# Three broadcast multiplications of a language-model tower, split by sequence on VectorE

## The chip, the cores and the metric

The kernel runs on one core of one Trainium2 chip. The metric is the device time of one execution in microseconds, the median of three runs. Engines are named as in the profile: PE is TensorE, DVE is VectorE, ACT is ScalarE, POOL is GpSimd, SP is SyncE.

## The reference

There are 64 sequences of 128 tokens. Each goes through three stages, and the kernel must give the last `h`:

```python
h = tok_ref(x, ...)                          # spectrum features, 2-layer MLP, width 64
h = h + attn_ref(layernorm(h), ...)          # chunked state-space mixer, 4 heads, width 256
h = h + ffn_ref(layernorm(h), ...)           # 8 experts, hidden 256, the best 2 per token

def layernorm(x):                            # no gain, no offset
    return (x - mean(x)) / sqrt(var(x) + 1e-5)

# end of attn_ref
y = y * silu(z)
y = y * rsqrt(mean(y * y) + 1e-05) * norm_w
return y @ out_proj_w.T
```

## The kernel before

The sequences are worked in 16 groups of 4 (`GB` = 4). Tokens lie on the 128 partitions, so a scalar that belongs to a token of one sequence is one value per partition, and a group has four columns of such scalars. The tile `h` holds for every group and sequence two versions of width 64: the value itself (index 0) and the value with its mean taken off (index 1). Layer normalisation is then a product of version 1 and a reciprocal root.

Each engine has an instruction stream of its own, written by hand, and semaphores tie them. There are two parts. In the first, a step `k` runs `step` on all engines: token features and MLP for the group k-1 to k-3, the normalised tokens of group k-4 (`udup`, line 814, two copies side by side but for a last column that is constant), and their transposes. In the second, `lstep` works at step k on the mixer of group m = k, the rest of the mixer of group o = k-1, the experts of group f = k-2 and the output of group r = k-3. Steps 4 to 15 of the second part are a loop on the chip (12 turns); the others are written out. So there is no scheduler: the order of an engine is that of the code.

The names that matter, in the order of VectorE's second part: `u2T` (line 960, a cast of the experts' transposed input), `prod` (line 917), `score`, `dec` (line 931 the exponents), the gating from `top` to `comb` (lines 975 to 1006), `hid` (line 907), `yvar` (line 1022), `dec` again (line 942, `mix`, four sequences), and between `mix(2)` and `mix(3)` the residual sum: `hadd` (line 1032) is the projected mixer output in PSUM bank 0 times `yrstd`, and line 1036 adds it to `h`. Behind it come `ssq`, `var` (lines 1043, 1045), and `u2` (line 1052), the experts' input, which waits for `rstd3` from GpSimd; then `res` (line 1059) and the two halves of `yg` (line 953). TensorE transposes `u2` (line 1219) first in the next step.

GpSimd does in each step, among others, `dec` plus a diagonal (`skip`, line 526, four times), the square `hsq` (line 559), the power `rstd3` (line 564), and then the sums of `prod` (line 534, two) and `acc` (line 542). In the first part it does `wsc` (line 485), `csq` (line 494) and two powers.

Three places of TensorE wait for the bank 0 to be read. They name `hadd_ready`, the end of line 1032:

```python
                        if live(o):
                            pe.wait_ge(hadd_ready, o + 1)
```

Of the kernel before, what the change touches and what calls it, by code (L numbers as in the profile page):

```python
# [26 lines left out]
ALU = mybir.AluOpType  # L27
# [4 lines left out]
D, HID = 64, 128  # L32
# [5 lines left out]
GB = 4  # L38
# [39 lines left out]
def build(nc, inp, out):  # L78
    with ExitStack() as ctx:
        def sb(name, shape, dt=F32):  # L80
            return ctx.enter_context(nc.sbuf_tensor(name, shape, dt))

        def sem(name):
            return ctx.enter_context(nc.semaphore(name))

        bank = [ctx.enter_context(nc.psum_tensor(f"bank{i}", [128, 512], F32)) for i in range(8)]
# [53 lines left out]
        h = sb("h", [128, NG, GB, 2, D])  # L140
# [16 lines left out]
        rstd2 = sb("rstd2", [128, 2, GB])  # L157
        udup = sb("udup", [128, 2, GB, 2, D])
# [15 lines left out]
        ysum = sb("ysum", [128, GT])  # L174
        yvar = sb("yvar", [128, GB])
        yrstd = sb("yrstd", [128, GB])
        hadd = sb("hadd", [128, GB, 2, D])
        hsq2 = sb("hsq2", [128, GB, D])
        ssq3 = sb("ssq3", [128, GB])
        var3 = sb("var3", [128, GB])  # L180
        rstd3 = sb("rstd3", [128, GB])
        u2 = sb("u2", [128, GB, 2, D])
# [64 lines left out]
        u_ready = sem("u_ready")  # L247
# [33 lines left out]
        yvar_ready = sem("yvar_ready")  # L281
        yrstd_ready = sem("yrstd_ready")
        o_ps = sem("o_ps")
        hadd_ready = sem("hadd_ready")
        h2_ready = sem("h2_ready")
        hsq2_ready = sem("hsq2_ready")
        ssq3_ready = sem("ssq3_ready")
# [2 lines left out]
        u2_ready = sem("u2_ready")  # L290
# [415 lines left out]
        def _(dve):  # L706
# [88 lines left out]
            def step(k, slot):  # L795
                f, b, c, d, q, e = k - 1, k - 2, k - 3, k - 4, k - 5, k - 6
                fs, bs, cs_, ds_ = (slot - 1) % 2, slot, (slot - 1) % 2, slot
                if live(b):
                    dve.wait_ge(rstd1_ready, b + 1)
                    if after(b, 2):  # L800
                        dve.wait_ge(hnT_ps, b - 1)
                    dve.tensor_tensor(hn[:, bs], bank[bs][:, :].rearrange("p (b c) -> p b c", b=GB),
                                      rstd1[:, bs, :, None].to_broadcast([128, GB, HID]),
                                      ALU.mult).then_inc(hn_ready, 1)
                if live(c):
                    dve.wait_ge(h1_ps, c + 1)
                    dve.tensor_tensor(h[:, c], bank[4][:, :].rearrange("p (b i d) -> p b i d", b=GB, i=2),
                                      b2x[:, None, :, :].to_broadcast([128, GB, 2, D]), ALU.add) \
                       .then_inc(h1_ready, 1)
                if live(d):  # L810
                    dve.wait_ge(rstd2_ready, d + 1)
                    if after(d, 2):
                        dve.wait_ge(uT_ps, d - 1)
                    dve.tensor_tensor(udup[:, ds_, :, :, 0:D - 1],
                                      h[:, d, :, 1, None, 0:D - 1].to_broadcast([128, GB, 2, D - 1]),
                                      rstd2[:, ds_, :, None, None].to_broadcast([128, GB, 2, D - 1]),
                                      ALU.mult).then_inc(u_ready, 1)
                if live(f):
                    dve.wait_ge(ssq1_ready, f + 1)
                    dve.tensor_scalar(var1[:, fs], ssq1[:, fs], 1.0 / HID, LN_EPS, ALU.mult, ALU.add) \  # L820
                       .then_inc(var1_ready, 1)
                if live(q):
                    uT = bank[5][:, :].rearrange("p (b t) -> p b t", b=GB)
                    dve.wait_ge(uhi_ready, 2 * q + 1)
                    dve.tensor_tensor(ut_parts[D:128, bass.ts(q, GB), PAD:PAD + T], uT[D:128],
                                      ut_pair[D:128, bass.ts(q, GB), PAD + 1:PAD + T + 1], ALU.subtract) \
                       .then_inc(ulo_ready, 1)
                if live(e):
                    dve.wait_ge(dt_ps, e + 1)
                    dve.tensor_scalar(dt[:, bass.ts(e, GB * NH)], bank[6][:, 0:GB * NH], 1.0 / WSCALE, None,  # L830
                                      ALU.mult).then_inc(dt_copied, 1)
                if live(c):
                    dve.wait_ge(csq_ready, c + 1)
                    dve.tensor_reduce(ssq2[:, cs_], csq[:, cs_], AX.X, ALU.add).then_inc(ssq2_ready, 1)
                    dve.wait_ge(ssq2_ready, c + 1)
                    dve.tensor_scalar(var2[:, cs_], ssq2[:, cs_], 1.0 / D, LN_EPS, ALU.mult, ALU.add) \
                       .then_inc(var2_ready, 1)
                if isinstance(k, int) and k < NCH - 1:
                    coefficients(k + 1)
                if at(k, 1):  # L840
                    input_weights()
                if isinstance(k, int) and 2 <= k < 2 + KW:
                    conv_weights(k - 2)
# [55 lines left out]
            def lstep(k, slot):  # L899
                m, o, f, r = k, k - 1, k - 2, k - 3  # L900
# [72 lines left out]
                if live(f):  # L973
                    for b in range(GB):
                        ins = dve.max(top[:, b, :], score[:, b, :])
# [5 lines left out]
                    for b in range(GB):  # L981
                        ins = dve.max_index(topi[:, b, :], top[:, b, :], score[:, b, :])  # L982
# [46 lines left out]
                if live(o):  # L1029
                    dve.wait_ge(o_ps, o + 1)  # L1030
                    dve.wait_ge(yrstd_ready, o + 1)
                    dve.tensor_tensor(hadd[:, :, :, :], bank[0][:, :].rearrange("p (b i d) -> p b i d", b=GB, i=2),
                                      yrstd[:, :, None, None].to_broadcast([128, GB, 2, D]),
                                      ALU.mult).then_inc(hadd_ready, 1)
                    dve.wait_ge(hadd_ready, o + 1)
                    dve.tensor_tensor(h[:, o], h[:, o], hadd[:, :, :, :], ALU.add).then_inc(h2_ready, 1)
                mix(3)
                if at(k, 0):
                    soft_middle(1)
# [8 lines left out]
                if live(o):  # L1048
                    dve.wait_ge(rstd3_ready, o + 1)
                    if after(o, 1):  # L1050
                        dve.wait_ge(u2T_ps, o)
                    dve.tensor_tensor(u2[:, :, :, :], h[:, o, :, 1, None, :].to_broadcast([128, GB, 2, D]),  # L1052
                                      rstd3[:, :, None, None].to_broadcast([128, GB, 2, D]),
                                      ALU.mult).then_inc(u2_ready, 1)
                if live(r):
                    dve.wait_ge(out_ps, r + 1)
                    if after(r, 1):
# [10 lines left out]
        def _(pe):  # L1068
# [82 lines left out]
            def lstep(k, slot):  # L1151
                m, o, f, r = k, k - 1, k - 2, k - 3

                def project_x(i):

                    if i == 0 and after(m, 4):
                        pe.wait_ge(res_ready, m - 3)
                    elif i == 0 and after(m, 2):
                        pe.wait_ge(hadd_ready, m - 1)
                    elif i == 0 and after(m, 1):  # L1160
                        pe.wait_ge(bc_ready, 2 * m)
                    if i == 1 and live(o):
                        pe.wait_ge(yg_ready, 2 * o + 1)
                    for j in range(2):
                        seq = m * GB + (2 * i + j)
                        for n, (u, c0, w_) in enumerate(conv_parts):
                            ins = pe.matmul(bank[2 * i][:, j * DI:(j + 1) * DI], u[:, seq, c0:c0 + T],  # L1167
                                            w_[:, 0:DI], start=(n == 0), stop=(n == len(conv_parts) - 1))
                    ins.then_inc(x_ps, 1)
# [67 lines left out]
                for n in range(NQ // 2):  # L1237
# [12 lines left out]
                    if n == 1 and live(f):  # L1250

                        pe.wait_ge(gate, 7 * f + 7)
                        for j in range(GB):
                            ins = pe.transpose(bank[1][0:E, j * T:(j + 1) * T], comb[:, j, :], ident[:, :])
# [35 lines left out]
                    if n == 6 and live(r):  # L1290

                        if at(k, L_STEPS - 1):
                            parts = [prod[:, p, :] for p in range(NP)]
                            pe.wait_ge(prod_ready, NP * NG)
                        else:
                            parts = [acc[:, :]]
                            pe.wait_ge(acc_sum, (NP - 1) * (r + 1))
                        if live(o):
                            pe.wait_ge(hadd_ready, o + 1)
                        elif after(r, 1):  # L1300
                            pe.wait_ge(res_ready, r)
                        for j in range(GB):
                            for n_, part in enumerate(parts):
                                ins = pe.matmul(bank[0][:, j * D:(j + 1) * D], part[:, j * T:(j + 1) * T],  # L1304
                                                pairs[:, :], start=(n_ == 0), stop=(n_ == len(parts) - 1))
                        ins.then_inc(out_ps, 1)
# [54 lines left out]
```

## Time and profile before

| | us |
|---|---|
| time, median of 3 runs | 635.63 (632.92 to 636.61) |
| span of the profiled execution | 630.3 |
| median time less that span | 5.3 |
| PE busy | 541.5 (86%) |
| DVE busy | 514.9 (82%) |
| ACT busy | 337.3 (54%) |
| POOL busy | 302.9 (48%) |

The profiled execution has no time of its own beside the span, so the median is set against it. The span runs from the first to the last instruction; busy time is the time with an instruction of that engine under way. An instruction's duration in the trace includes what it waits for inside the engine, and rows of one engine may overlap by some hundredths of a microsecond, as a next instruction starts before the last has ended.

### The profile page before, as it was taken

What the parts mean: (1) busy time and instruction counts of PE and PEld (TensorE: products, weight loads), DVE (VectorE), ACT (ScalarE), POOL (GpSimd) and SP (SyncE); (2) the same over time, 40 slices, a digit from 0 to 9 for tenths busy, and PEclk for the clock granted to TensorE, in tenths of its full rate; (3) what the DMA queues carried; (4) which work ended last, traced back from release to release, by engine and by line L of the source; (5) the groups of instructions that cost most, each with busy time, mean ns of one, the idle gap of its engine ahead of it and who ended that gap; (6) DMA issues with size and microseconds to landing.
All of it is one profiled execution on the core that took longest, in us unless ns stands there. A gap on an engine that the chain in (4) does not pass through costs nothing.

```text
span 630.3 us, 12309 instructions
## 1 busy us (share of the span) xinstructions
PE 541.5 (86%) x3426; PEld 299.0 (47%) x3426; DVE 514.9 (82%) x1409; ACT 337.3 (54%) x606; POOL 302.9 (48%) x273
## 2 busy tenths in 40 slices
PE   0367776667999999999999999999999999997987
PEld 0145555445554545454545454554545454543424
DVE  1689988778798989898989888888989898989462
ACT  0356778754647464656554555465564646463332
POOL 2967875335162636353635344352626263536220
PEclk9998888667999999999999999999999999999999
DMA  5500000111042231404040404041413223120312
GB/s 116 116 1 2 0 2 2 71 68 67 24 117 58 87 76 68 114 31 134 8 134 8 134 8 134 9 133 27 118 48 100 66 76 98 45 68 9 69 38 56
DMA packets 28559, 40.01 MB, mean 63 GB/s; under 512 B 16691, under 2 KB 17654, under 8 KB 26358
## 3 DMA queue, kind: packets, MB, share of 16 engines
q1 hardware_dynamic: 21846, 37.86, 21.9%
q10 hardware_dynamic: 6688, 1.83, 1.8%
q8 instruction: 13, 0.21, 0.1%
q14 instruction: 12, 0.10, 0.1%
HBM read 37.20 MB, written 2.49 MB: 63 GB/s over the span
## 4 chain that ended last, share of the span: by engine, by line
PE 56%; DVE 18%; issue 12%; POOL 6%; ACT 4%; DVEq 1%; DMA 1%; SPq 0%; POOLq 0%; ACTq 0%
PE bank L1211 17%; PE bank L1197 13%; PE bank L1287 5%; PE bank L1320 4%; PE bank L1304 3%; PE bank L1266 2%; PE bank L1277 2%; DVE dec L931 2%; POOL inv L472 2%; PE bank L1167 2%; DVE u2T L960 2%; DVE hid L907 2%; DVE prod L917 2%; DVE topi L982 2%; PE bank L1219 1%
## 5 line engine op out<-in xcount | busy, mean ns | idle before, releaser
L637 ACT ACTIVATE hid<-bank,eb 128x512 f32<-128x512 f32 x176 | 115.2, 682 | 95.5 <-PE bank L1197 95.1
L1211 PE MATMUL bank<-hid,ew 128*64 128x512 f32 x512 | 136.5, 616 | 1.2 <-ACT hid L637 1.0
L1197 PE MATMUL bank<-u2T,ew_hi 128*128 128x512 f16 x256 | 97.7, 382 | 6.8 <-DVE hid L907 5.3
L526 POOL TENSOR_TENSOR dec<-dec,dskip_eye 128x512 f32<-128x512 f32 x64 | 80.5, 1270 | 37.6 <-DVE dec L942 37.6
L1197 PE MATMUL bank<-u2T,ew_lo 128*128 128x512 f16 x256 | 97.0, 379 | 0.0
L907 DVE TENSOR_SCALAR hid<-bank,eb 128x512 f32<-128x512 f32 x80 | 59.7, 747 | 33.7 <-PE bank L1197 33.7
L931 DVE SCALAR_TENSOR_TENSOR dec<-csb,cs,mask 128x128 f32<-128x128 f32 x256 | 82.1, 388 | 4.5 <-DVE score L968 4.2
L553 POOL TENSOR_TENSOR yrstd<-yvar,mhalf 128x4 f32<-128x4 f32 x16 | 16.3, 1018 | 129.3 <-DVE yvar L1022 129.3
L942 DVE SCALAR_TENSOR_TENSOR dec<-dec,dt,bank 128x128 f32<-128x128 f32 x256 | 69.8, 340 | 3.6 <-ACT dec L658 2.0
L1197 PEld LDWEIGHTS bank<-u2T,ew_hi 128*128 128x128 f16 x256 | 25.7, 100 | 68.2 <-ACT hid L637 37.7
L1211 PEld LDWEIGHTS bank<-hid,ew 128*64 128x64 f32 x512 | 28.8, 135 | 57.9 <-issue 46.9
L917 DVE SCALAR_TENSOR_TENSOR prod<-bank,eb,share 128x512 f32<-128x512 f32 x64 | 47.4, 744 | 8.1 <-DMA share<-share_dram 5.3
L645 ACT ACTIVATE xs<-bank 128x512 f32<-128x512 f32 x32 | 19.1, 598 | 62.8 <-PE bank L1167 62.8
L1320 PE MATMUL bank<-dec,xs 128*64 128x128 f32 x512 | 36.8, 289 | 9.2 <-POOL dec L526 9.2
L534 POOL TENSOR_TENSOR prod<-prod 128x512 f32<-128x512 f32 x30 | 42.9, 1430 | 1.4
L1167 PE MATMUL bank<-wc_hi,ut_parts 128*128 128x256 f16 x256 | 42.6, 290 | 0.0
L1320 PEld LDWEIGHTS bank<-dec,xs 128*64 128x64 f32 x512 | 34.4, 145 | 16.0 <-issue 9.0
L542 POOL TENSOR_TENSOR acc<-prod 128x512 f32<-128x512 f32 x15 | 19.0, 1268 | 43.8 <-DVE prod L917 43.8
L658 ACT ACTIVATE dec<-dec 128x512 f32<-128x512 f32 x64 | 35.0, 618 | 0.2
L1287 PE MATMUL bank<-wo,yg 128*128 128x128 f32 x256 | 34.1, 289 | 0.0
L1052 DVE TENSOR_TENSOR u<-h,rstd 128x512 f32<-128x512 f32 x16 | 25.5, 1593 | 9.2 <-POOL rstd L564 9.2
L1084 PE MATMUL bank<-wsc,shift_sb 97*128 97x512 f32 x32 | 22.3, 784 | 12.2 <-POOL wsc L485 11.9
(177 smaller groups left out, 1055.2 us busy)
## 6 DMA issues: line engine op xcount, KB each, us to landing
csb<-cs_dram SPq DMA_DIRECT2D x16, 1024.0 KB, 5.6
share<-share_dram SPq DMA_DIRECT2D x32, 512.0 KB, 5.9
out_tower<-res SPq DMA_DIRECT2D x16, 128.0 KB, 2.0
dec<-in_ew1T ACTq DMA_DIRECT2D x2, 512.0 KB, 9.1
prod<-in_convT SPq DMA_DIRECT2D x1, 768.0 KB, 12.5
ew<-in_ew2T ACTq DMA_DIRECT2D x1, 512.0 KB, 14.9
csb<-in_winT SPq DMA_DIRECT2D x2, 161.0 KB, 6.9
csb<-in_winT SPq DMA_DIRECT2D x1, 322.0 KB, 10.8
```

The costliest lines, as they stand in the source:

```text
L526: pool.tensor_tensor(dec[:, b], dec[:, b], dskip_eye[:, :, :], ALU.add).then_inc(skip_ready, 1)
L534: pool.tensor_tensor(prod[:, 0, :], prod[:, 0, :], prod[:, p, :], ALU.add) \
L637: act.activation(hid[:, q % 4, :], bank[4 + q % 2][:, :], ACT.Relu, bias=eb1[:, half(q):half(q) + 1]) \
L907: dve.tensor_scalar(hid[:, q % 4, :], bank[4 + q % 2][:, :], eb1[:, half(q):half(q) + 1], 0.0, ALU.add, ALU.max).then_inc(hid_dve, 1)
L917: dve.scalar_tensor_tensor(prod[:, p, :], down_bank(f + 2, p)[:, :], eb2[:, p:p + 1], share[:, p, :], ALU.add, ALU.mult).then_inc(prod_rea ...
L931: ins = dve.scalar_tensor_tensor(dec[:, b, i, :], csb[:, col, :], cs[:, bass.ds(m * (GB * NH) + col, 1)], mask[:, :], ALU.subtract, ALU.min)
L942: ins = dve.scalar_tensor_tensor(dec[:, b, i, :], dec[:, b, i, :], dt[:, bass.ds(m * (GB * NH) + (b * NH + i), 1)], bank[1][:, b * T:(b + ...
L1167: ins = pe.matmul(bank[2 * i][:, j * DI:(j + 1) * DI], u[:, seq, c0:c0 + T], w_[:, 0:DI], start=(n == 0), stop=(n == len(conv_parts) - 1))
L1197: ins = pe.matmul(bank[4 + q % 2][:, :], w_[:, half(q) * 128:(half(q) + 1) * 128], u2T[:, :], start=(n == 0), stop=(n == 1))
L1211: pe.matmul(down_bank(k, p)[e * D:(e + 1) * D, :], ew2[:, half(q), :], hid[:, q % 4, :], start=(j == 0), stop=(j == 1)).then_inc(down_done, 1)
L1287: ins = pe.matmul(bank[0][:, j * 2 * D:(j + 1) * 2 * D], yg[:, i, j * T:(j + 1) * T], wo[:, i].rearrange("p i d -> p (i d)"), start=(i == ...
L1320: ins = pe.matmul(bank[2 + i][hh * HD:(hh + 1) * HD, j * T:(j + 1) * T], xs[:, slot, j, 2 * i + hh, :], dec[:, j, 2 * i + hh, :], start=Tr ...
```

## The change

Three `tensor_tensor` instructions work on a whole group of four sequences and read the scalar as a tensor that is broadcast along the row. Each becomes four instructions, one per sequence, that take the scalar as a per-partition operand: `udup` and `u2` become `tensor_scalar`, and the pair of `hadd` and the sum becomes `scalar_tensor_tensor` with multiply and add, straight from PSUM into `h`. The tile `hadd` and its semaphore are gone (their declarations are left out below), and TensorE's waits name `h2_ready`, which comes after the last of the four.

```diff
@@ -811,10 +809,11 @@
                     dve.wait_ge(rstd2_ready, d + 1)
                     if after(d, 2):
                         dve.wait_ge(uT_ps, d - 1)
-                    dve.tensor_tensor(udup[:, ds_, :, :, 0:D - 1],
-                                      h[:, d, :, 1, None, 0:D - 1].to_broadcast([128, GB, 2, D - 1]),
-                                      rstd2[:, ds_, :, None, None].to_broadcast([128, GB, 2, D - 1]),
-                                      ALU.mult).then_inc(u_ready, 1)
+                    for b in range(GB):
+                        ins = dve.tensor_scalar(udup[:, ds_, b, :, 0:D - 1],
+                                                h[:, d, b, 1, None, 0:D - 1].to_broadcast([128, 2, D - 1]),
+                                                rstd2[:, ds_, b:b + 1], None, ALU.mult)
+                    ins.then_inc(u_ready, 1)
                 if live(f):
                     dve.wait_ge(ssq1_ready, f + 1)
                     dve.tensor_scalar(var1[:, fs], ssq1[:, fs], 1.0 / HID, LN_EPS, ALU.mult, ALU.add) \
@@ -1029,11 +1028,11 @@
                 if live(o):
                     dve.wait_ge(o_ps, o + 1)
                     dve.wait_ge(yrstd_ready, o + 1)
-                    dve.tensor_tensor(hadd[:, :, :, :], bank[0][:, :].rearrange("p (b i d) -> p b i d", b=GB, i=2),
-                                      yrstd[:, :, None, None].to_broadcast([128, GB, 2, D]),
-                                      ALU.mult).then_inc(hadd_ready, 1)
-                    dve.wait_ge(hadd_ready, o + 1)
-                    dve.tensor_tensor(h[:, o], h[:, o], hadd[:, :, :, :], ALU.add).then_inc(h2_ready, 1)
+                    for b in range(GB):
+                        hb = h[:, o, b].rearrange("p i d -> p (i d)")
+                        ins = dve.scalar_tensor_tensor(hb, bank[0][:, b * 2 * D:(b + 1) * 2 * D], yrstd[:, b:b + 1],
+                                                       hb, ALU.mult, ALU.add)
+                    ins.then_inc(h2_ready, 1)
                 mix(3)
                 if at(k, 0):
                     soft_middle(1)
@@ -1049,9 +1048,10 @@
                     dve.wait_ge(rstd3_ready, o + 1)
                     if after(o, 1):
                         dve.wait_ge(u2T_ps, o)
-                    dve.tensor_tensor(u2[:, :, :, :], h[:, o, :, 1, None, :].to_broadcast([128, GB, 2, D]),
-                                      rstd3[:, :, None, None].to_broadcast([128, GB, 2, D]),
-                                      ALU.mult).then_inc(u2_ready, 1)
+                    for b in range(GB):
+                        ins = dve.tensor_scalar(u2[:, b], h[:, o, b, 1, None, :].to_broadcast([128, 2, D]),
+                                                rstd3[:, b:b + 1], None, ALU.mult)
+                    ins.then_inc(u2_ready, 1)
                 if live(r):
                     dve.wait_ge(out_ps, r + 1)
                     if after(r, 1):
@@ -1156,7 +1156,7 @@
                     if i == 0 and after(m, 4):
                         pe.wait_ge(res_ready, m - 3)
                     elif i == 0 and after(m, 2):
-                        pe.wait_ge(hadd_ready, m - 1)
+                        pe.wait_ge(h2_ready, m - 1)
                     elif i == 0 and after(m, 1):
                         pe.wait_ge(bc_ready, 2 * m)
                     if i == 1 and live(o):
@@ -1296,7 +1296,7 @@
                             parts = [acc[:, :]]
                             pe.wait_ge(acc_sum, (NP - 1) * (r + 1))
                         if live(o):
-                            pe.wait_ge(hadd_ready, o + 1)
+                            pe.wait_ge(h2_ready, o + 1)
                         elif after(r, 1):
                             pe.wait_ge(res_ready, r)
                         for j in range(GB):
```

What stands on VectorE around the residual sum in step 3 of the second part, before (`decay_ready` is ScalarE's exponential, `o_ps` the projection in PSUM):

```order
L942 SCALAR_TENSOR_TENSOR dec<-dec,dt,bank 128x128 [waits decay_ready]
L942 SCALAR_TENSOR_TENSOR dec<-dec,dt,bank 128x128 x3
L1032 TENSOR_TENSOR hadd<-bank,yrstd 128x512 [waits yrstd_ready,o_ps]
L1036 TENSOR_TENSOR h<-h,hadd 128x512 [waits hadd_ready]
L942 SCALAR_TENSOR_TENSOR dec<-dec,dt,bank 128x128 [waits decay_ready]
L942 SCALAR_TENSOR_TENSOR dec<-dec,dt,bank 128x128 x3
```

And now:

```order
L941 SCALAR_TENSOR_TENSOR dec<-dec,dt,bank 128x128 [waits decay_ready]
L941 SCALAR_TENSOR_TENSOR dec<-dec,dt,bank 128x128 x3
L1033 SCALAR_TENSOR_TENSOR h<-bank,yrstd,h 128x128 [waits yrstd_ready,o_ps]
L1033 SCALAR_TENSOR_TENSOR h<-bank,yrstd,h 128x128 x3
L941 SCALAR_TENSOR_TENSOR dec<-dec,dt,bank 128x128 [waits decay_ready]
L941 SCALAR_TENSOR_TENSOR dec<-dec,dt,bank 128x128 x3
```

Two instructions of 512 columns, the second of which waits for the first, have become four of 128 that don't wait for each other. In the loop the order is the same, with one address instruction (`ISA`) ahead of each of the four, where there was one ahead of line 1036.

The end of the same step on VectorE, from the variance to the first instruction of the next step, before:

```order
L1045 TENSOR_SCALAR var<-ssq 128x4 [waits ssq3_ready]
L917 SCALAR_TENSOR_TENSOR prod<-bank,eb,share 128x512 [waits share_loaded,down_done]
L1052 TENSOR_TENSOR u<-h,rstd 128x512 [waits u2T_ps,rstd3_ready]
L1059 TENSOR_TENSOR res<-bank,h 128x256 [waits out_ps]
L953 TENSOR_TENSOR yg<-bank,zs 128x512 [waits o_ps,zs_ready,y_ps]
L953 TENSOR_TENSOR yg<-bank,zs 128x512 [waits zs_ready,y_ps]
L960 CAST u2T<-bank 128x512 [waits hid_ps]
```

And now:

```order
L1044 TENSOR_SCALAR var<-ssq 128x4 [waits ssq3_ready]
L916 SCALAR_TENSOR_TENSOR prod<-bank,eb,share 128x512 [waits share_loaded,down_done]
L1052 TENSOR_SCALAR u<-h,rstd 128x128 [waits u2T_ps,rstd3_ready]
L1052 TENSOR_SCALAR u<-h,rstd 128x128 x3
L1059 TENSOR_TENSOR res<-bank,h 128x256 [waits out_ps]
L952 TENSOR_TENSOR yg<-bank,zs 128x512 [waits o_ps,zs_ready,y_ps]
L952 TENSOR_TENSOR yg<-bank,zs 128x512 [waits zs_ready,y_ps]
L959 CAST u2T<-bank 128x512 [waits hid_ps]
```

The one `u` has become four; the semaphore wait for `rstd3` stands on the first, and nothing else has moved. `udup` in the first part changes in the same way, at the same place.

## Rows read from the trace of the kernel before

**Rows 1.** Top of the page, and its chain by engine.

```profile
span 630.3 us, 12309 instructions
...
PE 56%; DVE 18%; issue 12%; POOL 6%; ACT 4%; DVEq 1%; DMA 1%; SPq 0%; POOLq 0%; ACTq 0%
```

**Rows 2.** Busy time by stretch: start:end, length, then busy (instructions) of each engine.

```profile
31.00:87.00 56.00, 42.02 (x268) 30.13 (x266) 51.91 (x101) 37.59 (x129) 43.03 (x45) 0.94 0.00 1
...
225.30:553.80 328.50, 316.40 (x2048) 166.67 (x2046) 289.81 (x815) 183.25 (x276) 154.70 (x133) 1.00 0.28 75
```

**Rows 3.** Chain that ended last, one turn of the loop: start, us, what.

```profile
361.03 1.04 PE bank L1304 x8
...
366.67 0.60 PE bank L1219 x4
...
367.40 0.70 DVE u2T L960
...
375.95 0.20 DVE comb L1006
...
376.20 0.60 PE bank L1254 x4
...
396.52 0.60 PE bank L1219 x4
```

**Rows 4.** VectorE in order of time, same turn: start, us, engine, line, instruction.

```profile
358.46 0.68 DVE L1032 TENSOR_TENSOR hadd<-bank,yrstd 128x512 f32<-128x512 f32 x1
...
360.36 1.11 DVE L942 SCALAR_TENSOR_TENSOR dec<-dec,dt,bank 128x128 f32<-128x128 f32 x4
...
364.09 1.64 DVE L1052 TENSOR_TENSOR u<-h,rstd 128x512 f32<-128x512 f32 x1 [0.59 <-POOL rstd L564]
365.65 0.41 DVE L1059 TENSOR_TENSOR res<-bank,h 128x256 f32<-128x256 f32 x1
365.99 1.41 DVE L953 TENSOR_TENSOR yg<-bank,zs 128x512 f32<-128x512 f32 x2
367.40 0.69 DVE L960 CAST u2T<-bank 128x512 f16<-128x512 f32 x1
```

**Rows 5.** GpSimd: same turn in order of time; then the page's group of line 526.

```profile
363.91 2.95 POOL L534 TENSOR_TENSOR prod<-prod 128x512 f32<-128x512 f32 x2
...
L526 POOL TENSOR_TENSOR dec<-dec,dskip_eye 128x512 f32<-128x512 f32 x64 | 80.5, 1270 | 37.6 <-DVE dec L942 37.6
```

**Rows 6.** VectorE groups over the whole span: busy us, mean ns of one.

```profile
L720 DVE TENSOR_SCALAR w1c<-w1x,rowsum 97x128 f32<-97x128 f32 x1 | 0.3, 286 | 0.0
...
L868 DVE TENSOR_SCALAR csT<-share 128x128 f32<-128x128 f32 x2 | 0.4, 216 | 0.0
```

**Rows 7.** Line 1052 alone: shortest, median and longest duration, ns.

```profile
L1052 DVE TENSOR_TENSOR u<-h,rstd x16: 693/1641/1759, 156.5 to 598.3; 128x512 f32<-128x512 f32 x16
```

**Rows 8.** Order of time near 17 us.

```profile
16.50 1.04 POOL L485 TENSOR_TENSOR wsc<-w1c,coef 97x512 f32<-97x512 f32 x1 [1.21 <-DVE coef L742]
...
16.89 0.69 DVE L751 TENSOR_SCALAR w2x<-w2x,rowsum 128x64 f32<-128x64 f32 x1
```

**Rows 9.** Order of time, one step of the first loop.

```profile
73.42 1.04 POOL L485 TENSOR_TENSOR wsc<-w1c,coef 97x512 f32<-97x512 f32 x1
...
73.60 1.40 DVE L814 TENSOR_TENSOR udup<-h,rstd 128x504 f32<-128x504 f32 x1
...
74.42 1.05 POOL L494 TENSOR_TENSOR csq<-h 128x256 f32 x1
...
74.92 0.57 DVE L820 TENSOR_SCALAR var<-ssq 128x4 f32<-128x4 f32 x1
...
75.52 0.70 DVE L825 TENSOR_TENSOR ut_parts<-bank,ut_pair 64x512 f32 x1
```

**Rows 10.** Chain that ended last, second step of the second part.

```profile
150.72 0.61 DVE hadd L1032
...
153.00 1.04 DVE dec L942 x4
```

More of the change, by code:

```diff
@@ L176, in build @@
         yrstd = sb("yrstd", [128, GB])
-        hadd = sb("hadd", [128, GB, 2, D])
         hsq2 = sb("hsq2", [128, GB, D])
@@ L283, in build @@
         o_ps = sem("o_ps")
-        hadd_ready = sem("hadd_ready")
         h2_ready = sem("h2_ready")
```

## The prediction

> **What bounds the kernel now.** I read the page's chain by engine first [rows 1]: TensorE holds 56% of the chain that ended last, VectorE 18%. The windows then say where [rows 2]. In the long loop (225.3 to 553.8) TensorE is busy 316.4 of 328.5 us and VectorE 289.8; in the first part (31 to 87) VectorE is busy 51.9 of 56.0 and TensorE 42.0. So the first part is VectorE's, and the loop looks like TensorE's. The chain in one turn of the loop is finer than that [rows 3]. From the transposes at 366.67 to the same point at 396.52 a turn takes 29.85 us. TensorE has the chain from 376.20 to the end of the turn, without a break. From 367.40 (the cast of `u2T`) to 376.15 (the end of `comb`) VectorE has it: TensorE's transpose of `comb` waits for that. So a microsecond of VectorE work is worth a microsecond only where it moves the start of the `u2T` cast or lies behind it. The changed instructions of the loop lie ahead of it, in TensorE's stretch, and the question is how they move the cast.
>
> How tight is that place? VectorE goes from `u` at 364.09 to `res`, the two `yg` and the cast without a gap [rows 4]. The second `yg` needs the last matmul of the stretch, which ends at about 366.67 where the chain's transposes begin [rows 3], and 365.99 plus half of 1.41 is 366.70. So making VectorE earlier gains less than 0.1 us a turn, while making it later costs the whole of the delay.
>
> **The change, part by part.**
>
> *Residual sum (line 1032 with 1036).* Out go a PSUM product and an SBUF sum, 358.46 to the next instruction at 360.36, 1.90 us [rows 4]. In come four `scalar_tensor_tensor` of 128x128 with one operand in PSUM, one in SBUF and a per-partition scalar, the shape of line 942, of which four take 1.11 us [rows 4] and hold the engine about 1.03 (the next starts before the last has ended, by 0.08: `u` at 364.09 plus 1.64 is 365.73, `res` starts at 365.65). So VectorE is 0.87 us earlier from there on, and with it the square, the variance, the reciprocal root and GpSimd's `prod` sums. It is worth nothing by itself in the loop, by the paragraph above. TensorE now waits for `h2_ready` in place of `hadd_ready` before it writes bank 0. That comes at 358.46 + 1.11 = 359.6 in place of 359.14, and the first user (line 1304) starts at 361.03 [rows 3]: 1.4 us of cover, cost nothing. Without that cover it would be 0.4 us a turn.
>
> *Experts' input (line 1052).* One `tensor_tensor` of 128x512 becomes four `tensor_scalar` of 128x128, all in SBUF. No row shows the new form in this place, so first its own price. Line 720 is a `tensor_scalar` of 97x128 by a per-partition scalar and took 286 ns; line 868, the same length by a constant, 216 [rows 6]. Less the 0.08 of overlap a further one costs 0.21, four cost 0.29 + 3 x 0.21 = 0.92. The old form takes 0.69 when nothing disturbs it [rows 7]. So the work by itself gets dearer by 0.2 us. What decides is that in the loop it takes 1.64. It starts at 364.09, just behind GpSimd's `prod` sums at 363.91. Two of those need 2 x 1.27 alone and here take 2.95, 0.41 more [rows 5]. That reads as taking turns: `prod` sum 1 runs to 365.18, `u` really starts at 365.73 - 0.69 = 365.04, sum 2 waits until 363.91 + 2.95 - 1.27 = 365.59. Each lets go 0.14 before its row ends.
>
> Do the new pieces take turns as well? Near 17 us a `tensor_scalar` of only 128x64 by a per-partition scalar took 0.69 while GpSimd was inside `wsc` [rows 8]; it ended when `wsc` did. So this form waits. And behind `udup` the engine's next `tensor_scalar` (line 820, 128x4, 74.92) took 0.57, because GpSimd's `csq`, asked for at 74.42 while `udup` ran, was served first [rows 9]. A GpSimd instruction that is waiting gets in between two VectorE instructions. The new form offers it three such places. Worked on the turn shown, with 0.87 taken off everywhere: sum 1 from 363.04 to 364.31; piece 1 from 364.17, lets go at 364.32; sum 2 from there to 365.59, lets go at 365.45; pieces 2 to 4 from 365.45; `res` at 365.45 + 3 x 0.21 = 366.08 where it stood at 365.65. **+0.42 us a turn**, all of it on the cast's start. Queued behind it are `res`, both `yg`, the cast and the gating up to `comb`, and TensorE waits for the last. The loop has 12 turns: +5.0. The two steps written out ahead of it have the same order: +0.5 each, +1.0. The last such step meets a long wait for TensorE: 0. Bounds: nothing (the pieces run together, 0.92 from 364.17 leaves the second `yg` on TensorE) and +0.6 a turn.
>
> The Trainium skill says the same of the port from the other side (SBUF — State Buffer, Who interferes with whom): a `tensor_scalar` in a two-port mode and GpSimd exclude each other for a whole instruction, and the one that issues first has it. The rows agree as far as they go: 1.64 for 0.69. Another of its rules speaks against the change by itself (VectorE: DVE Perf Modes, The TRN2 errata): a fixed cost is paid once per instruction, so large tiles are better. By the rule alone `u` would be dearer only by the 0.2 of the sum above; by the row it is 0.2 and a turn of GpSimd's.
>
> *Normalised tokens (line 814).* The same exchange, 128x504 to four of 128x126, in the part that VectorE bounds. In the step shown [rows 9]: `wsc` lets go at 74.32; piece 1, lets go at 74.47; `csq`, half of a 128x512 and so 0.64, to 75.11, lets go at 74.97; pieces 2 to 4 end their hold at 75.60. The variance then finds the port free and takes 0.20: line 825 starts at 75.80, not 75.52, +0.28. Seven steps look like this (54 to 87 us): +2.0. The earlier ones are held by GpSimd's powers, the later by ScalarE: 0. Bounds: -2.5 (no exclusion) and +4.
>
> *Between the parts.* In the second step of the second part the chain runs through the residual sum, 150.72 to 153.00 [rows 10]. 2.28 becomes 1.03. What follows also waits for GpSimd's additions of 1.27 each, so I take -1.0 of the 1.25.
>
> **Sum.** 2.0 - 1.0 + 1.0 + 5.0 = +7.0 us on a span of 630.3, so 637.3. The median shown, 635.63, stands 5.3 above the span of the profiled execution, which I leave as it is: **642.6 us**.
>
> **Rivals.**
> 1. *GpSimd doesn't get in between* (the pieces hold the port, or are asked for ahead). For it: the pieces are only about 0.2 apart and sum 2 asks 0.17 after sum 1 has let go, so the order is close. Against it: line 820 in rows 9. Loop 0, the two steps ahead of it -1.0, between the parts -1.0, first part +2.0: 635.6, no change. Chance 0.2.
> 2. *The new form doesn't touch GpSimd at all*, one element per cycle through one port, and the change is faster. For it: 286 ns for 128 elements is also what one element per cycle would give, since line 942's kind takes 1.11 for four. Against it: 216 at line 868, and rows 8. Then `u` costs 1.03 with no wait, the loop gains at most 0.08 a turn (-1.0), `udup` goes from 1.32 to 1.03 and frees `csq` (-0.35 in seven steps, -2.5), between the parts -1.0, ahead of the loop -1.2: -5.7, 629.9. It decides from the first `udup` behind a running `wsc`. Chance 0.25, with other ways of gaining from three fewer operand streams.
> 3. *The added addressing.* In the loop every piece has an address instruction of its own. Line 931 has these too, and they hide behind the instruction ahead; if they did not, some 0.1 us each, eight a turn, with half of them ahead of the cast: +5 on top. Chance inside the slower case, 0.05.
>
> **How the numbers follow.** A measurement of this kernel tells about 0.5% (3.2 us) from no change. My forecast has 0.55 with rival 3, and its own range is 638.8 to 646. Slower 0.55, within 0.5% 0.2, faster 0.25. The range that leaves no more than 2 in 10 out reaches over rival 1 into rival 2: 629.5 to 646.
>
> **What would show it.** Right: the turn of the loop is 30.3 us instead of 29.85; of the four pieces of `u` the first and one other are over 1 us, the others under 0.3; the two `prod` sums take less than 2.95 together; `hadd`'s 1.90 is 1.03. Wrong: pieces of `u` all near 0.29 or 0.34 behind a running `prod` sum (rival 1 or 2), a turn of 29.8, or a first part (31 to 87) that gets shorter.

## The result, and the profile after

| | before | after |
|---|---|---|
| time, median of 13 runs each on the same chip | 634.97 us | 638.36 us |
| ratio | | 1.0073, 95% interval 1.0052 to 1.0094 |
| span of the profiled execution | 630.3 us | 634.9 us |

The medians differ by 3.4 us; the forecast was 7.0. The ratio, which is close to that of the means (634.8 and 639.3), says 4.6 us, with 3.3 to 6.0 for its interval. The two differ because the 13 times of after lie in two groups with nothing between them, seven from 635.9 to 638.4 and six from 641.0 to 642.1, while those of before all lie from 632.7 to 636.7. The profiled execution of after took 636.99 us and so is one of the seven. Its time is 2.1 more than its span, and the other runs show 1.8 to 2.3. So the 5.3 between median and span of before was mostly one quick execution, not launch time, and comparisons below go by medians, by ratios or by distances inside a trace.

The top of the page after and its chain by engine, for [rows 1]:

```profile
span 634.9 us, 12521 instructions
...
PE 51%; DVE 18%; issue 14%; POOL 8%; ACT 4%; DMA 2%; DVEq 1%; SPq 1%; POOLq 0%; ACTq 0%
```

The same two windows as [rows 2] (start:end, length, then busy time and instructions of PE, PE weight loads, VectorE, ScalarE, GpSimd):

```profile
31.00:87.00 56.00, 45.92 (x268) 33.08 (x267) 51.19 (x125) 36.87 (x128) 39.85 (x44) 0.88 0.00 1
...
225.30:553.80 328.50, 317.09 (x2047) 166.58 (x2046) 291.80 (x870) 183.21 (x275) 151.29 (x133) 1.00 0.28 75
```

GpSimd's chain share went from 6 to 8%, and in the loop the busy times of TensorE and VectorE moved by 0.7 and 2.0 us of 328.5. The chain of one turn after, for [rows 3]:

```profile
370.92 0.60 PE bank L1219 x4
...
380.37 0.20 DVE comb L1005
380.61 0.60 PE bank L1254 x4
...
400.94 0.60 PE bank L1219 x4
401.73 0.69 DVE u2T L959
```

From one `u2T` cast to the next (371.88 to 401.73) is 29.85 us, as before. Over eleven turns, cast to cast, the mean is 29.89 for 29.84, so the loop lost about 0.5 us in all and not 5.0. VectorE and GpSimd in that turn, in order of time, for [rows 4, 5]; line 1052 is shown as two narrow windows give it, so that its pieces separate:

```profile
362.87 1.12 DVE L1033 SCALAR_TENSOR_TENSOR h<-bank,yrstd,h 128x128 f32 x4
363.91 1.11 DVE L941 SCALAR_TENSOR_TENSOR dec<-dec,dt,bank 128x128 f32<-128x128 f32 x4
...
367.46 2.69 POOL L532 TENSOR_TENSOR prod<-prod 128x512 f32<-128x512 f32 x2
...
367.64 1.18 DVE L1052 TENSOR_SCALAR u<-h,rstd 128x128 f32 x1 [0.59 <-POOL rstd L562]
...
368.94 1.49 DVE L1052 TENSOR_SCALAR u<-h,rstd 128x128 f32 x2
370.35 0.41 DVE L1059 TENSOR_TENSOR res<-bank,h 128x256 f32<-128x256 f32 x1
370.68 1.27 DVE L952 TENSOR_TENSOR yg<-bank,zs 128x512 f32<-128x512 f32 x2
```

The residual sum is 1.04 long (before 1.90, -0.86). From the start of `u` to `res` it is 2.71 (before 1.56, +1.15). The first piece takes 1.18 behind `prod` sum 1, the second is short, the third is long again (the last two together 1.49): GpSimd's sum 2 has gone in between pieces 2 and 3. Net `res` is 0.29 later against `mix(2)`. But from `res` to the cast it is 1.53 where it was 1.75 [rows 4], so only 0.07 reaches the cast.

The largest loss sits elsewhere, 3.5 us at the last `udup`, 113 us in. There, before:

```profile
112.17 1.89 ACT L612 ACTIVATE ew_hi<-dec 128x2048 f16<-128x2048 f32 x1
...
112.65 1.01 POOL L505 TENSOR_TENSOR rstd<-var,mhalf 128x4 f32<-128x4 f32 x1 [1.55 <-DVE var L836]
113.69 0.69 DVE L814 TENSOR_TENSOR udup<-h,rstd 128x504 f32<-128x504 f32 x1 [0.93 <-POOL rstd L505]
114.14 4.16 POOL L516 TENSOR_TENSOR ew_lo<-dec,ew_hi 128x2048 f16<-128x2048 f32 x1 [0.48 <-ACT ew_hi L612]
```

and after:

```profile
111.44 1.89 ACT L610 ACTIVATE ew_hi<-dec 128x2048 f16<-128x2048 f32 x1
...
112.54 1.01 POOL L503 TENSOR_TENSOR rstd<-var,mhalf 128x4 f32<-128x4 f32 x1 [2.14 <-DVE var L835]
113.51 4.06 POOL L514 TENSOR_TENSOR ew_lo<-dec,ew_hi 128x2048 f16<-128x2048 f32 x1
113.58 4.66 DVE L813 TENSOR_SCALAR udup<-h,rstd 128x126 f32<-128x126 f32 x4 [0.93 <-POOL rstd L503]
```

GpSimd's subtraction `ew_lo` (a split of the experts' weights, once per run, 4 us) needs ScalarE's `ew_hi` and stands behind the last `rstd` in GpSimd's order. Before, `rstd` ended at 113.66 and `ew_hi` at 114.06, so GpSimd had to wait and `udup` went first. After, `ew_hi` is done at 113.33 and `rstd` at 113.55. The subtraction starts 0.07 ahead of `udup`, and `udup` takes 4.66, 4.0 more than before. VectorE's next instruction starts 4.69 behind the start of the last `udup`, before 1.02. The first `u2T` cast comes 48.74 us behind that start, before 45.22.

One step of the first loop after, for [rows 9]:

```profile
73.92 1.04 POOL L483 TENSOR_TENSOR wsc<-w1c,coef 97x512 f32<-97x512 f32 x1
74.10 1.90 DVE L813 TENSOR_SCALAR udup<-h,rstd 128x126 f32 x4
...
75.92 0.16 DVE L819 TENSOR_SCALAR var<-ssq 128x4 f32<-128x4 f32 x1
76.11 0.70 DVE L824 TENSOR_TENSOR ut_parts<-bank,ut_pair 64x512 f32 x1
```

`udup` to line 824 is 2.01, before 1.92 [rows 9]: +0.09, with the shape that was forecast (`csq` inside `udup`, and the variance at its bare 0.16).

### The profile page after: what moved, and what is told of

The parts are those of the page before. It is cut to its first block, busy times and chain, and to the rows that moved or that the text cites. A ratio compares the mean times of both kernels' runs of the same rounds, so it can differ in the third digit from the quotient of the medians.

```text
span 634.9 us, 12521 instructions
## 1 busy us (share of the span) xinstructions
PE 546.5 (86%) x3426; PEld 301.7 (48%) x3426; DVE 523.8 (83%) x1537; ACT 337.5 (53%) x606; POOL 293.1 (46%) x273
## 4 chain that ended last, share of the span: by engine, by line
PE 51%; DVE 18%; issue 14%; POOL 8%; ACT 4%; DMA 2%; DVEq 1%; SPq 1%; POOLq 0%; ACTq 0%
PE bank L1211 15%; PE bank L1197 12%; PE bank L1287 4%; PE bank L1320 4%; PE bank L1304 3%; PE bank L1266 2%; PE bank L1277 2%; DVE dec L930 2%; POOL inv L470 2%; POOL dec L524 2%; PE bank L1167 2%; DVE prod L916 2%; DVE hid L906 2%; DVE u2T L959 2%; POOL wsc L483 2%
## 5 line engine op out<-in xcount | busy, mean ns | idle before, releaser
L1052 DVE TENSOR_SCALAR u<-h,rstd 128x128 f32 (+1 forms) x64 | 42.6, 725 | 9.2 <-POOL rstd L562 9.2
L532 POOL TENSOR_TENSOR prod<-prod 128x512 f32<-128x512 f32 x30 | 38.9, 1296 | 1.4
```

Source lines behind the costliest of these rows:

```text
L1052: ins = dve.tensor_scalar(u2[:, b], h[:, o, b, 1, None, :].to_broadcast([128, 2, D]), rstd3[:, b:b + 1], None, ALU.mult)
```

## The experiments

Each run is timed against the kernel before on the same chip; ratios are to it, with 95% intervals.

**One part at a time.** The kernel before with one of the three exchanges.

The first has the four `scalar_tensor_tensor` and `h2_ready` for `hadd_ready` throughout:

```diff
-                    dve.tensor_tensor(hadd[:, :, :, :], bank[0][:, :].rearrange("p (b i d) -> p b i d", b=GB, i=2),
...
+                    for b in range(GB):
+                        hb = h[:, o, b].rearrange("p i d -> p (i d)")
+                        ins = dve.scalar_tensor_tensor(hb, bank[0][:, b * 2 * D:(b + 1) * 2 * D], yrstd[:, b:b + 1],
+                                                       hb, ALU.mult, ALU.add)
```

The second and the third have one of these:

```diff
+                        ins = dve.tensor_scalar(u2[:, b], h[:, o, b, 1, None, :].to_broadcast([128, 2, D]),
+                                                rstd3[:, b:b + 1], None, ALU.mult)
```
```diff
+                        ins = dve.tensor_scalar(udup[:, ds_, b, :, 0:D - 1],
+                                                h[:, d, b, 1, None, 0:D - 1].to_broadcast([128, 2, D - 1]),
+                                                rstd2[:, ds_, b:b + 1], None, ALU.mult)
```

Expected of the residual sum alone:

> The kernel before with the residual sum alone split (four scalar_tensor_tensor; udup and u2 whole, as before). Theory A (a GpSimd instruction gets in between the pieces that read SBUF through the port it shares; TensorE bounds the loop): the sum takes 1.04 instead of 1.90 us and meets no port, the two written-out steps ahead of the loop gain 0.9 to 1.2 each, the loop nothing: 2 to 2.5 us faster than before, about 632.7. Theory B (every split costs its extra instructions): no gain or up to 1 us slower.

Expected of `u2` alone:

> The kernel before with the experts' input alone split (residual sum and udup as before). Theory A: the four pieces hold VectorE 2.71 us instead of 1.56, 1.15 more; the slack ahead of the u2T cast is 0.2, so a turn of the loop takes 29.85 + 0.9 = 30.75 and the kernel is 12 x 0.9 + 2 x 1.1 = 13 us slower, about 648. Theory B (the pieces' wait lies beside other work anyway, as in the changed kernel whose turn is 29.85): within 1 us of before.

Expected of `udup` alone:

> The kernel before with the normalised tokens alone split. Theory A: the first part stays as long as before up to 104 us (a step with running csq 0.1 longer at most, the early ones shorter); the last udup meets the 4.1 us subtraction of the experts' weights on GpSimd and takes 4.66 instead of 0.69, of which 3.5 reach the start of the second part: 3.5 us slower, about 638.5. Theory B (only the price of the pieces, 0.2 us each time, in the steps that VectorE bounds): 1 to 2 us slower, and the last udup near 0.9.

Measured: residual sum 631.65 (0.9969, 0.9943 to 0.9995), `u2` 645.76 (1.0189, 1.0150 to 1.0228), `udup` 638.63 (1.0075, 1.0044 to 1.0106), before 633.99. The three differences, -2.3, +11.8 and +4.6, add up to +14.1, the whole change to +3.4: they don't add. In the trace of `udup` alone the last `udup` takes 4.65 us, too, with the subtraction 0.07 ahead of it, but only 2.3 us reach the first cast (47.52 for 45.22). `u2` alone, VectorE in order of time:

```profile
371.85 2.77 DVE L1053 TENSOR_SCALAR u<-h,rstd 128x128 f32 x4 [0.59 <-POOL rstd L564]
...
376.08 0.67 DVE L960 CAST u2T<-bank 128x512 f16<-128x512 f32 x1
...
406.78 0.67 DVE L960 CAST u2T<-bank 128x512 f16<-128x512 f32 x1
```

The turn is 30.70, +0.86, which is about the 1.14 that `u` is longer less the 0.22 that the `yg` pair can take up. The residual sum alone, same place:

```profile
365.88 1.41 DVE L951 TENSOR_TENSOR yg<-bank,zs 128x512 f32<-128x512 f32 x2 [0.78 <-PE bank L1318]
367.28 0.69 DVE L958 CAST u2T<-bank 128x512 f16<-128x512 f32 x1
```

Its 0.87 turns into 0.78 in which VectorE waits for TensorE, and a turn is 29.80. So the same microsecond is worth 0.04 a turn when VectorE gains it and most of its length when it is lost.

**The last `udup` whole.** I first read the loss at 113 us as GpSimd getting in between the pieces.

```diff
+                    if at(d, NG - 1):
+                        dve.tensor_tensor(udup[:, ds_, :, :, 0:D - 1],
+                                          h[:, d, :, 1, None, 0:D - 1].to_broadcast([128, GB, 2, D - 1]),
+                                          rstd2[:, ds_, :, None, None].to_broadcast([128, GB, 2, D - 1]),
...
+                    else:
+                        for b in range(GB):
```

> The changed kernel, but the udup of the last group is one tensor_tensor as before. Theory A: takes back the 3.5 us, the changed kernel's 638.4 becomes 634.9, no different from before; if the wait for the share transfer in step 3 (1.5 us in the changed kernel's profile) is chance and is gone too, 633.5. Theory B (the loss is spread over the 12 turns and the 16 groups): 638.

Measured: 637.8 (1.0061, 1.0034 to 1.0089), no different from the kernel after. That theory fell. The trace shows why; the last `udup` is one instruction again and no shorter:

```profile
113.12 1.90 ACT L610 ACTIVATE ew_hi<-dec 128x2048 f16<-128x2048 f32 x1
...
115.22 4.06 POOL L514 TENSOR_TENSOR ew_lo<-dec,ew_hi 128x2048 f16<-128x2048 f32 x1
115.28 4.53 DVE L813 TENSOR_TENSOR udup<-h,rstd 128x504 f32<-128x504 f32 x1 [0.93 <-POOL rstd L503]
```

The subtraction is already under way. It is not the last `udup` that lets it ahead but the two before it, which take 1.25 for 0.67 each and so delay the variance and `rstd`, while ScalarE keeps its pace. Counted from the start of the third last `udup` (here at 106.88, before at 105.92), `ew_hi` starts 6.24 later, before 6.25, but the last variance starts 7.11 later, before 6.48.

**The subtraction held back.** So the order is put right on GpSimd and the whole change is kept.

```diff
             pool.wait_ge(scaled, 2)
+            pool.wait_ge(u_ready, NG)
             pool.tensor_tensor(ew1_lo[:, :], ew1[:, :], ew1_hi[:, :], ALU.subtract) \
```

> The kernel after, but GpSimd waits for the last udup before it starts the subtraction ew1_lo (128x2048, 4.06 us). Theory A now: the +3.5 us that the change puts between the last udup and the second part come from that subtraction getting ahead of the last udup, since the udup of the group before is longer and so the last rstd2 later than ScalarE's ew1_hi. Then the last udup takes 0.9 to 1.3 us again, the subtraction runs from about 114.6 to 118.6 (first needed at about 126), the first cast of u2T is 3.5 us earlier than after, and the span is about 631.5, the median 634.5 to 635.5, the ratio to the kernel before 0.998 to 1.002. Rival: the loss belongs to the four instructions themselves or to what stands behind them; then the median stays at 638.

Measured: 634.65 (1.0021, 0.9997 to 1.0044), against 1.0073 without the wait: 3.3 us back by the ratios, whose intervals don't overlap.

```profile
114.49 1.01 POOL L503 TENSOR_TENSOR rstd<-var,mhalf 128x4 f32<-128x4 f32 x1 [2.14 <-DVE var L836]
115.53 0.87 DVE L814 TENSOR_SCALAR udup<-h,rstd 128x126 f32<-128x126 f32 x4 [0.93 <-POOL rstd L503]
116.54 4.06 POOL L515 TENSOR_TENSOR ew_lo<-dec,ew_hi 128x2048 f16<-128x2048 f32 x1 [1.04 <-DVE udup L814]
```

The four pieces take 0.87, and the first cast comes 44.63 behind their start (before 45.22, after 48.74). With the run above, and `udup` alone, this shows where the loss arises. Its size is less sure: part of the 3.3 is that none of these twelve times lies above 636.8, while six of after's thirteen lie above 641.

**The change without `udup`.** The kernel after, with line 813 as before.

> The change without its udup part: residual sum and u2 split, udup whole as before. Theory A: alone the residual sum gave -2 us and the split u2 +10.3; together they don't add up to +8.3, since the 0.86 us by which the residual sum is earlier cancels all but some hundredths of what u2 loses ahead of the u2T cast. The turn is 29.85 to 29.90, udup and the subtraction ew1_lo stand as before, and the median is 634 to 635.5, that of the kernel before, 3 to 4 us under the kernel after. Rival (costs add): 642 to 643.

Measured: 634.42 (0.9995, 0.9970 to 1.0020). -2.3 and +11.8 make nothing together, so the loss of the whole change is that of `udup`. The turn is 29.87 in the mean.

**`u` with GpSimd held off.**

```diff
+                if live(o):
+                    pool.wait_ge(u2_ready, o + 1)
                 add_pair(1)
                 add_pair(2)
```

> The kernel after, but GpSimd's two prod sums wait until u2 is written, so no GpSimd instruction can come between its pieces. Theory A: the four pieces take 0.9 us together instead of 2.71 from start to res, the prod sums 1.27 each, res is about 0.2 to 0.9 us earlier, but the turn stays at 29.85, since the second yg waits for TensorE; the median is that of the kernel after, 638, within 1. Rival: the pieces are slow by themselves (their address instructions, operands); then they stay above 1.5 us together.

Measured: 636.93 (1.0043, 1.0018 to 1.0067).

```profile
369.07 0.88 DVE L1054 TENSOR_SCALAR u<-h,rstd 128x128 f32 x4 [0.59 <-POOL rstd L562]
...
371.83 1.41 DVE L954 TENSOR_TENSOR yg<-bank,zs 128x512 f32<-128x512 f32 x2 [1.56 <-PE bank L1322]
373.24 0.69 DVE L961 CAST u2T<-bank 128x512 f16<-128x512 f32 x1
...
403.03 0.69 DVE L961 CAST u2T<-bank 128x512 f16<-128x512 f32 x1
```

The pieces alone are 0.88 long; the other 1.9 us of the 2.79 are GpSimd's turns. VectorE then waits 1.56 for TensorE, and the turn is 29.79: in this loop GpSimd's turns cost 0.1 us each time round.

**Can VectorE's stretch from the cast to `comb` be shorter?** The turn is bound by TensorE and by this stretch, which none of the three exchanges touches. Before, two instructions in it wait for GpSimd:

```profile
369.84 1.27 POOL L542 TENSOR_TENSOR acc<-prod 128x512 f32<-128x512 f32 x1 [2.98 <-DVE prod L917]
...
370.05 2.00 DVE L931 SCALAR_TENSOR_TENSOR dec<-csb,cs,mask 128x128 f32<-128x128 f32 x4 [0.35 <-DVE score L968]
...
373.60 1.28 POOL L550 TENSOR_TENSOR ysum<-ysq 128x512 f32<-128x512 f32 x1
...
373.65 1.25 DVE L987 CAST topf<-topi 128x8 f32<-128x8 uint32 x1
```

So `acc` was moved behind `egap` and both sums held until `topf` is written, with the kernel before and with the residual sum split:

```diff
                     pool.tensor_tensor(egap[:, :], euler[:, :], gap[:, :], ALU.pow).then_inc(egap_ready, 1)
+                    pool.wait_ge(gate, 7 * f + 4)
+                if live(r) and not at(k, L_STEPS - 1):
...
+                    pool.tensor_tensor(acc[:, :], prod[:, 0, :], prod[:, NP - 1, :], ALU.add).then_inc(acc_sum, 1)
```

> The kernel before, but GpSimd's sum acc stands behind the power egap, and it and ysum wait until VectorE has done its cast of the gating mask. In the kernel before they run beside VectorE's chain from the u2T cast to comb, where the first exponent (L931) and a cast wait for the shared port, together about 2 us a turn. Theory A: that chain is what the turn's length hangs on, so the cast-to-comb time goes from 8.5 to about 7.6 and the turn from 29.85 to between 28.9 and 29.5, the loop 5 to 10 us shorter, median 625 to 630. Rival: TensorE itself bounds the turn (its own stream between the transposes of u2 and of comb is as long); then the turn stays within 0.1 of 29.85, median 635. A second one: the held sums now collide with yvar and the wait for acc on TensorE, and the turn is longer.

> The kernel before with the residual sum alone in four pieces, and the order of GpSimd's sums of the run beside it. The residual sum alone gave 0.997. Theory A: the two add up at most, so 2 us less than that run, 623 to 628; with VectorE's chain shorter the earlier residual sum may be worth a further 0.1 to 0.3 us a turn. Rival: as for the run beside it, the turn stays at 29.85 and the median at 631 to 632.

Measured: 634.4 (1.0006, 0.9982 to 1.0029) and 632.18 (0.9977, 0.9956 to 0.9998). No gain, and neither rival was the reason:

```profile
370.32 1.14 DVE L932 SCALAR_TENSOR_TENSOR dec<-csb,cs,mask 128x128 f32<-128x128 f32 x4 [0.35 <-DVE score L969]
...
373.55 1.29 POOL L546 TENSOR_TENSOR acc<-prod 128x512 f32<-128x512 f32 x1 [0.51 <-DVE topf L988]
373.64 2.47 DVE L997 TENSOR_TENSOR pick<-iota,topf 128x32 f32<-128x32 f32 x2
...
374.80 1.26 POOL L551 TENSOR_TENSOR ysum<-ysq 128x512 f32<-128x512 f32 x1
```

The wait is only moved: line 932 is down to 1.14, and the two `pick`, 0.34 before, take 2.47: the first waits for `acc` (1.25), the second for `ysum` (1.30). The release was too early: behind `topf` there are seven short instructions up to the end of `comb`, 1.2 us where none waits, and the two `pick` are among them. The next runs wait for `gate` at `7 * f + 7`, the end of `comb`: with the kernel before, with the residual sum split, and with the whole change and the subtraction held.

> The kernel before, with GpSimd's acc and ysum held until comb is written, not only until topf. Held until topf they ran back to back under the two pick instructions, which then took 2.47 us instead of 0.34, so the run took the waits off L931 and topf and put them on pick, and the turn did not move. Theory A (VectorE's chain from the u2T cast to comb bounds the turn together with TensorE): now the chain has none of the three waits, cast to comb goes from 8.55 to about 6.6, TensorE's idle of 1.47 us before the transpose of comb is used, the turn is between 28.4 and 29.2, and the median 615 to 626. Rival: what then ends last (ysum, needed on TensorE about 6 us after comb, or TensorE itself) gives most of it back and the turn stays above 29.6.

> The same hold with the residual sum alone in four pieces. Theory A: the run beside it less 1 to 3 us, since the residual sum alone gave 2 us and, where VectorE's lead grows, an earlier residual sum is still worth little in the loop.

> The kernel after, with the subtraction ew1_lo held behind the last udup and acc and ysum held behind comb. Theory A: the split u2 costs 1.0 to 1.3 us ahead of the u2T cast and the residual sum gives 0.87 back; if the cast is now later than TensorE by that, the median is 1 to 4 us above the run with the residual sum alone.

Measured: 615.76 (0.9691, 0.9661 to 0.9721), **611.91** (0.9640, 0.9609 to 0.9672) and 616.77 (0.9707, 0.9677 to 0.9738); before 635.31. The middle one, its window of the loop (columns as above) and VectorE in a turn:

```profile
225.30:540.00 314.70, 314.43 (x2051) 167.94 (x2049) 261.35 (x838) 183.56 (x277) 154.03 (x132) 1.00 0.29 79
```

```profile
356.28 1.41 DVE L952 TENSOR_TENSOR yg<-bank,zs 128x512 f32<-128x512 f32 x2 [0.79 <-PE bank L1319]
...
360.33 1.14 DVE L930 SCALAR_TENSOR_TENSOR dec<-csb,cs,mask 128x128 f32<-128x128 f32 x4 [0.35 <-DVE score L967]
...
363.66 0.29 DVE L995 TENSOR_TENSOR pick<-iota,topf 128x32 f32<-128x32 f32 x2
...
364.24 0.19 DVE L1005 TENSOR_TENSOR comb<-pick 128x32 f32<-128x32 f32 x1
```

Cast (357.69) to the start of `comb` is 6.55 us, before 8.55 [rows 3, 4], and TensorE is busy 314.4 of 314.7 us: the loop is now TensorE's alone, a turn 28.54. That also bounds what is left there. Splitting only the residual sum is the best of the three by 4 to 5 us; I had expected 1 to 3 over the first and 1 to 4 over the last. Against the first, that isn't won in the loop, where the turn is 28.54 in both traces. The first cast is already 3.0 us earlier (156.56 for 159.55), and the rest lies behind the last one.

## Why the prediction was right, and where it was not

Slower, and within the range. But the sum was +7.0 of which +5.0 in the loop, and what happened is +3.4 by the medians with +0.5 in the loop. It was right in sign partly by a loss that it did not have, and so far by luck. Of its own signs, the pieces of `u`, the two `prod` sums (2.69 for 2.95) and the residual sum came as said; the turn did not, it stayed at 29.85 instead of 30.3.

- *What bounds.* Right in its first half: VectorE earlier gains under 0.1 us a turn (0.04 with 0.78 of lead, 0.06 with 1.56). "Making it later costs the whole of the delay" is the step that failed. I set the second `yg` at 365.99 plus half of 1.41 and so found no slack. The pair's 1.41 already held a wait: where VectorE is late it takes 1.27 and from `res` to the cast 1.53 for 1.75. So 0.22 us of delay are free, and of the 0.29 by which `res` is late 0.07 is left.
- *Residual sum*: 0.87 forecast, 0.86 measured, and no wait of TensorE for the later `h2_ready` in the turn shown. In the kernel before, TensorE names `hadd_ready` in two places (lines 1159 and 1299), not three.
- *`u2`*: the mechanism was right. GpSimd's second `prod` sum goes in between, which the run with it held off shows (0.88 for 2.79). It goes behind piece 2 and not piece 1, and `u` is 1.15 longer, not 1.29. Alone it costs 0.86 a turn; the whole change pays for it with the residual sum. Of the Trainium skill's two rules (SBUF — State Buffer, Who interferes with whom; VectorE: DVE Perf Modes, The TRN2 errata) the traces agree with both: an instruction that is under way keeps the port to its end (the 4.53 us of the last `udup` behind the subtraction), and four instructions cost 0.88 for 0.69. What matters is the two together: every end of an instruction is a place where the other engine can come in.
- *`udup`*: +0.28 a step forecast, +0.09 in the step shown. Over the seven steps the starts of `hn` drift by 0.9 (from +0.01 to +0.92), not 2.0. For the whole first part this pair of traces flatters the change: its second step took 6.15 us in the trace of before and 4.72 in that of after, and both lengths occur in traces with `udup` whole. From the third `hn` to the last `udup` it is 74.43 before and 75.06 after; the other seven traces with `udup` whole show 74.2 to 74.7, the other five with it split 75.25 to 77.24. So by these the first part loses 0.8 to 2.8 us, nearer to the forecast.
- *"the later by ScalarE: 0"* is the second step that failed, and the costly one. The later steps lose little by themselves, but 0.6 us there reverses the order of the last `rstd` and `ew_hi`, and that costs 3.5 in the trace of after. Neither the last `udup` nor the subtraction was looked at; 0.4 us of distance (113.66 and 114.06) stood in the trace.
- *Between the parts*: -1.0 forecast. From the last `udup` to the first cast it is -0.6 with the subtraction held (44.63) and -0.07 with the residual sum alone (45.15); four other traces with the residual sum split and the last `udup` undisturbed show 42.87 to 44.54, so one trace doesn't settle this term.
- *Steps ahead of the loop*: +0.5 each forecast. The first gained 0.67 (28.73 for 29.40). The third cast is 1.6 later, of which 1.46 is a wait of `prod` (line 916, at 211.56) for the transfer `share`. The kernel with GpSimd's order alone changed waits there too (1.21), so the split is not needed for it. Of the fourteen traces twelve wait in that step (1.20 to 1.90), all eleven with some split and one of the three without. The profiled execution of before is one of the two that don't, and it is quick (630.3 and 2.1 are 632.4, its median 634.97). Whether its missing wait is chance was not tried.
- *Rivals*: 1 and 2 are out, since GpSimd does come in between and the new form does wait for it. Rival 3, the address instructions, is out for `u` (0.88 with them; 0.92 without was forecast).

## What to carry to other kernels

Before one instruction is cut into several, look at what the other engine on the shared port has queued: each cut is an entrance, and a long instruction that is ready at that moment costs its whole length. Read slack from a row that is known not to wait, never from one that may contain the wait. And look for port waits in the stretch that bounds the loop before trimming any other; when they are moved, hold them to the end of the stretch, since a hold released seven short instructions (1.2 us) ahead of it gave nothing and at its end 3%.

## What the runs showed of the hardware

- The two engines took turns in these places, where both had work ready: `acc`, `pick`, `ysum`, `pick` (above) went like that at 32 columns just as `u` and the `prod` sums at 128. An instruction of less than 0.2 us is then 1.25 long. In the last `udup` only the first piece is long (4.07 of the 4.66); GpSimd has nothing queued behind the subtraction.
- `csq` (128x256) took 0.61 inside the split `udup` and 0.98 against the whole one at 110.12.
- A wait of 3.8 to 4.0 us at the last `udup` reached the first cast as 3.5 in the trace of after, as 2.3 with `udup` alone, and as 1.9 with the last `udup` whole.
- Two traces are of executions above 641 us: `udup` alone (641.98) and `u` with GpSimd held off (641.51). In both the granted TensorE clock falls to 0.50 of full speed, its level of 1.2 GHz, in each of the last two steps; in the trace of after it stays at 1.00 there. With `udup` alone that is from 586 to 592 us, behind four us in which TensorE was busy 2.12, and from 613 to 619, behind four us in which it was busy 2.26. In the same two places after shows 1.98 and 1.85 busy of four. From the cast before the last to the last it is 26.94 and 26.87 us in these two, after 25.84, and from there to the end 30.75 and 30.74, after 28.21: 3.6 us together. That is about the distance between the two groups of after's times. No execution of after above 641 was traced, so that its upper group is this was not shown.
